# Start of two expert stages: first gathers from the routing table, weights ahead of the bias, activation table at the top

## The chip, the cores and the metric

One Trainium2 chip, one core of it. The metric is the device time of one launch in microseconds (us). Lower is better.

## What is computed

The reference runs one layer over 3125 nodes of 256 features: a layer norm, then a graph convolution over 50000 edges followed by a mixture of 64 experts, beside it a linear-attention block with its own feed-forward part, then a second layer norm and a mixture of 8 experts. Both mixtures send each token to its two best experts. Cut to what matters here:

```python
def _moe_ff(x, Wg, bg, w1, b1, w2, b2):          # E = 64, D = 256, H = 512
    logits = x @ Wg + bg
    vals, idx = jax.lax.top_k(logits, TOP_K)      # TOP_K = 2
    gates = jax.nn.softmax(vals, axis=-1)
    ...
    h1 = gelu(einsum('ecd,edh->ech', h, w1) + b1[:, None, :])
    h2 = einsum('ech,ehd->ecd', h1, w2) + b2[:, None, :]
    ...
# second mixture, E = 8: the same form
h = gelu(xf @ w1 + bb1); y = h @ w2 + bb2; acc + we[:, None] * y
```

## The kernel before

The program is a row of phases, each of which allocates its semaphores, runs one block of code on each of the five engines, and ends in a barrier of all engines. `program` (L1783) calls them: `prepare`, `graph_and_mix`, then for the 64 experts `route`, `run_experts` (named `graph_experts`) and `combine`, then `batch_norm`, then for the 8 experts `route`, `run_experts` (named `dense_experts`) and `combine`. Nothing of a phase starts before the barrier of the one ahead of it.

`route` leaves tables in SBUF: `token_of` says for each block of 128 slots, in column m, which token row each slot takes; `pair_of` says which output row it goes to; `expert_of` and `same_of` say which expert a block has and whether it is that of the block before.

`run_experts` works through the blocks. In the texts x(m) is the gathered block m, w1(m) and w2(m) its expert's two weight matrices (512 KB each), turn(m), up(m) and down(m) TensorE's three jobs on it, always in program order:

- POOL gathers x(m) by an indirect DMA of 128 rows of 1 KB (L1415) and later scatters the result (L1423). The indices of a gather stand in `x_idx`, four columns that the DVE fills by a copy from `token_of` (`stage_x`, L1453).
- SP loads an expert number into a register and issues w1(m) (L1386) and w2(m) (L1388), after waits on `up_ready` and `down_ready`. A block with the expert of the block before gets its weights by a DVE copy (L1468).
- PE transposes x(m) (turn, L1521), DVE copies it to SBUF (`keep_x`, L1449), PE multiplies by w1 (up, L1531), ACT adds the bias b1 and applies Gelu (L1499), PE multiplies by w2 (down, L1541), DVE copies the result out (L1460).
- PE's order is turn(0), turn(1), up(0), and then in a loop turn(m+2), up(m+1), down(m).

Ahead of this the bias is prepared: SP issues the load of `b1_rows` (L1379) as its first instruction, PE transposes it (L1511), DVE copies it into `b1T` (L1441). Three facts of the order around it matter. PE raises `x_turned`, `up_ready` and `down_ready` by MU = 4 (the priming that lets the first loads and gathers go, L1513) only after its bias transposes. DVE fills the first columns of `x_idx` only after it has copied `b1T`. ACT's first Gelu comes with the first real block, and so does the load of its function table.

Of the kernel before, what the change touches and what calls it, by code (L numbers as in the profile page):

```python
# [7 lines left out]
ACT = mybir.ActivationFunctionType  # L8
# [17 lines left out]
W = 128  # L26
# [1323 lines left out]
def run_experts(nc, name, r, q, experts, w1, w2, b1):  # L1350

    cut = CUTS[experts]
    E, MU, W = experts, cut.unroll, cut.wide
    names = ("b1_in b1_turned b1_kept x_turned xT_kept up_ready hidden_ready down_ready y_kept x_idx passed"
             + "".join(f" x_in{n} w1_in{n} w2_in{n}" for n in range(MU)) + " y_stored0 y_stored1")
    with phase(nc, name, names) as k:
        s, sb = k.s, k.sb
        x_in, w1_in, w2_in = ([s[f"{w}{n}"] for n in range(MU)] for w in ("x_in", "w1_in", "w2_in"))
        y_stored = [s["y_stored0"], s["y_stored1"]]
        w1s, w2s = sb("w1s", [128, MU, DC, H]), sb("w2s", [128, MU, HC, D])  # L1360
        x_idx, y_idx = sb("x_idx", [B, MU * W], I32), sb("y_idx", [B, 2 * W], I32)
        x = sb("x", [B, MU * W, D])
        xT = sb("xT", [128, 2, DC, W * B])
        hidden = sb("hidden", [128, 2, HC, W * B])
        y = sb("y", [B, 2, W, D])
        b1_rows, b1T = sb("b1_rows", [E, H]), sb("b1T", [128, HC, E])
        xT_ps = [k.banks[v][:, 0:DC * W * B] for v in range(2)]
# [8 lines left out]
        with nc.Block() as block:  # L1376
            @block.sync
            def _(sp):
                sp.dma_start(b1_rows[:], b1).then_inc(s["b1_in"], 16)  # L1379

                def fetch(m, n):
# [22 lines left out]
                sp.sem_inc(s["passed"], 1)  # L1404
                sp.wait_ge(s["b1_in"], 16)

            @block.gpsimd
            def _(pool):
                def gather(m, n):

                    pool.wait_ge(s["x_idx"], m + 1)
                    pool.wait_ge(s["x_turned"], m + 1)
                    pool.sem_inc(s["passed"], 1)
                    for w in range(W * n, W * n + W):
                        nc.gpsimd.indirect_dma_start(out=x[:, w, :], out_offset=None, in_=q.tokens[:, :],  # L1415
                                                     in_offset=bass.IndirectOffsetOnAxis(ap=x_idx[:, w:w + 1], axis=0)).then_inc(x_in[n], 16)
# [8 lines left out]
                for m in range(MU + 2):  # L1425
                    gather(m, m % MU)
                with pool.Fori(0, loop_steps(pool)) as i:
# [10 lines left out]
            @block.vector  # L1438
            def _(dve):
                dve.wait_ge(s["b1_turned"], 1)  # L1440
                nc.vector.tensor_copy(b1T[:], k.banks[7][:, 0:HC * E].rearrange("p (c e) -> p c e", c=HC)).then_inc(s["b1_kept"], 1)  # L1441
                dve.wait_ge(s["b1_kept"], 1)
                dve.sem_inc(s["xT_kept"], 2)
                dve.sem_inc(s["y_kept"], 2)

# [5 lines left out]
                def stage_x(m, n):  # L1451

                    nc.vector.tensor_copy(x_idx[:, W * n:W * n + W], q.token_of[:, ds(W * m, W)]).then_inc(s["x_idx"], 1)  # L1453
# [8 lines left out]
                def copy_weights(m, n, ready, w_in, ws, landed):  # L1462

                    if reuse:
                        with dve.If(same(dve, m) == 1):
                            dve.wait_ge(ready, m + 1)
                            dve.wait_ge(w_in[(n - 1) % MU], landed)
                            nc.vector.tensor_copy(ws[:, n], ws[:, (n - 1) % MU]).then_inc(w_in[n], 16)  # L1468
                for m in range(MU):
                    stage_x(m, m)  # L1470
                for m in range(2):
                    keep_x(m, m)
                    stage_x(m + MU, m)
                copy_weights(1, 1, s["up_ready"], w1_in, w1s, 16)
# [15 lines left out]
            def _(act):  # L1490
                act.sem_inc(s["hidden_ready"], 2)
                act.wait_ge(s["b1_kept"], 1)

# [13 lines left out]
            @block.tensor  # L1507
            def _(pe):
                pe.wait_ge(s["b1_in"], 16)
                for c in range(HC):  # L1510
                    done = nc.tensor.transpose(k.banks[7][:, c * E:(c + 1) * E], b1_rows[:, c * 128:(c + 1) * 128], r.ident[0:E, 0:E])  # L1511
                done.then_inc(s["b1_turned"], 1)
                for primed in (s["x_turned"], s["up_ready"], s["down_ready"]):  # L1513
                    pe.sem_inc(primed, MU)

# [343 lines left out]
```

## Time and profile before

| | |
|---|---|
| median of 3 runs | 1508.32 us |
| lowest and highest run | 1504.49, 1509.18 us |
| profiled execution | 1504.28 us, span 1502.6 us |
| TensorE (PE) busy | 1226.2 us, 82% of the span |
| DVE, ACT, POOL busy | 694.8, 327.9, 715.9 us |
| mean granted TensorE clock | 0.863 of full speed |
| phase `graph_experts` | first DMA issue at 735.39, next phase's at 1082.23 us |
| phase `dense_experts` | first DMA issue at 1232.49, next phase's at 1453.66 us |

Span is the profiler's time from the first to the last instruction; the execution's own time has 1.7 us around it. A phase's first and last microseconds are read from the timeline, where each row is an instruction or a run of equal ones, with the idle time of its engine ahead of it and what ended that.

### The profile page before, as it was taken

What the parts mean: (1) busy time and instruction counts of PE and PEld (TensorE: products, weight loads), DVE (VectorE), ACT (ScalarE), POOL (GpSimd) and SP (SyncE); (2) the same over time, 40 slices, a digit from 0 to 9 for tenths busy, and PEclk for the clock granted to TensorE, in tenths of its full rate; (3) what the DMA queues carried; (4) which work ended last, traced back from release to release, by engine and by line L of the source; (5) the groups of instructions that cost most, each with busy time, mean ns of one, the idle gap of its engine ahead of it and who ended that gap; (6) DMA issues with size and microseconds to landing.
All of it is one profiled execution on the core that took longest, in us unless ns stands there. A gap on an engine that the chain in (4) does not pass through costs nothing. (4 is left out here: it accounts for less than half of the span.)

```text
span 1502.6 us, 28327 instructions
## 1 busy us (share of the span) xinstructions
PE 1226.2 (82%) x7815; PEld 1042.7 (69%) x7815; DVE 694.8 (46%) x1897; ACT 327.9 (22%) x941; POOL 715.9 (48%) x701
## 2 busy tenths in 40 slices
PE   3936996898989898982599999999585729999937
PEld 3724684686878686881299989899454618999934
DVE  5652475434242423256433323333476664656527
ACT  1620110111121212020233223333113213333310
POOL 1057677777777777301145555555300005656520
PEclk9977896898999998965599999999877559999965
DMA  5075234333333333120368898787340215222436
GB/s 131 2 244 165 74 88 152 102 96 101 103 102 104 101 103 104 56 65 22 101 220 276 252 319 260 259 280 239 115 129 22 68 33 178 69 95 70 125 108 177
DMA packets 125539, 199.45 MB, mean 133 GB/s; under 512 B 18640, under 2 KB 79978, under 8 KB 125471
## 3 DMA queue, kind: packets, MB, share of 16 engines
q1 hardware_dynamic: 88291, 108.65, 23.1%
q0 software_dynamic: 32400, 83.51, 18.9%
q10 hardware_dynamic: 4780, 6.43, 1.6%
q8 instruction: 36, 0.59, 0.2%
q14 instruction: 32, 0.26, 0.1%
HBM read 166.51 MB, written 37.03 MB: 135 GB/s over the span
## 5 line engine op out<-in xcount | busy, mean ns | idle before, releaser
L626 POOL DMA_INDIRECT graph_rows<-scaled_nodes,src_idx x391 | 399.7, 1022 | 139.9 <-issue 117.9
L990 PE MATMUL graph_psum<-graph_hot,graph_rows 128*128 128x128 f32 x1568 | 204.1, 294 | 13.7 <-DVE graph_hot L715 9.3
L990 PEld LDWEIGHTS graph_psum<-graph_hot,graph_rows 128*128 128x128 f32 x1568 | 199.7, 209 | 21.3 <-DVE graph_hot L715 11.6
L1531 PE MATMUL graph_experts_psum<-graph_experts_xT,graph_experts_w1s 128*128 128x128 f32 x1360 | 168.6, 278 | 4.9 <-DMA graph_experts_w1s<-in_gnn_w 4.9
L1531 PEld LDWEIGHTS graph_experts_psum<-graph_experts_xT,graph_experts_w1s 128*128 128x128 f32 x1360 | 160.8, 194 | 6.3 <-DVE graph_experts_xT L1449 5.0
L1541 PE MATMUL graph_experts_psum<-graph_experts_w2s,graph_experts_hidden 128*128 128x256 f32 x672 | 159.0, 379 | 0.0
L1499 ACT ACTIVATE graph_experts_hidden<-graph_experts_psum,graph_experts_b1T 128x128 f32<-128x128 f32 x340 | 97.2, 369 | 222.0 <-PE graph_experts_psum L1531 222.0
L1423 POOL DMA_INDIRECT graph_pairs<-graph_experts_y,graph_experts_y_idx x84 | 85.3, 1015 | 125.6 <-DVE graph_experts_x_idx L1453 89.3
L1415 POOL DMA_INDIRECT graph_experts_x<-graph_tokens,graph_experts_x_idx x90 | 91.1, 1013 | 82.5 <-DVE graph_experts_x_idx L1453 56.3
L1541 PEld LDWEIGHTS graph_experts_psum<-graph_experts_w2s,graph_experts_hidden 128*128 128x128 f32 x672 | 121.3, 190 | 13.2 <-issue 0.2
L729 DVE TENSOR_SCALAR graph_base_bc<-graph_base_bc 128x1 f32<-128x1 f32 x49 | 7.5, 154 | 264.5 <-PE graph_psum L990 253.3
L1063 PE MATMUL graph_psum<-graph_h2T,graph_w 128*128 128x512 f32 (+1 forms) x320 | 97.8, 462 | 18.3 <-ACT graph_h2T L929 18.3
L1531 PE MATMUL dense_experts_psum<-dense_experts_xT,dense_experts_w1s 128*128 128x128 f32 x848 | 104.5, 277 | 0.2 <-DVE dense_experts_xT L1449 0.2
L1531 PEld LDWEIGHTS dense_experts_psum<-dense_experts_xT,dense_experts_w1s 128*128 128x128 f32 x848 | 99.9, 194 | 0.6 <-issue 0.6
L1541 PE MATMUL dense_experts_psum<-dense_experts_w2s,dense_experts_hidden 128*128 128x256 f32 x416 | 98.5, 380 | 0.4 <-ACT dense_experts_hidden L1499 0.4
L1063 PEld LDWEIGHTS graph_psum<-graph_h2T,graph_w 128*128 128x128 f32 x320 | 53.6, 205 | 61.7 <-issue 42.2
L1415 POOL DMA_INDIRECT dense_experts_x<-dense_tokens,dense_experts_x_idx x58 | 66.9, 1154 | 55.4 <-DVE dense_experts_x_idx L1453 38.7
L1071 PE MATMUL graph_psum<-graph_w,xnT 128*125 128x256 f32 x400 | 89.3, 380 | 4.4 <-ACT xnT L934 4.4
L1499 ACT ACTIVATE dense_experts_hidden<-dense_experts_psum,dense_experts_b1T 128x128 f32<-128x128 f32 x212 | 60.6, 369 | 132.6 <-PE dense_experts_psum L1531 132.2
L1423 POOL DMA_INDIRECT dense_pairs<-dense_experts_y,dense_experts_y_idx x52 | 54.5, 1048 | 64.4 <-DVE dense_experts_x_idx L1453 47.0
L1071 PEld LDWEIGHTS graph_psum<-graph_w,xnT 128*125 128x125 f32 x400 | 73.9, 188 | 15.7 <-ACT xnT L934 5.3
L1541 PEld LDWEIGHTS dense_experts_psum<-dense_experts_w2s,dense_experts_hidden 128*128 128x128 f32 x416 | 75.1, 190 | 8.6 <-issue 0.5
(452 smaller groups left out, 1612.9 us busy)
## 6 DMA issues: line engine op xcount, KB each, us to landing
graph_experts_w1s<-in_gnn_w SPq DMA_DIRECT2D x64, 512.0 KB
graph_experts_w2s<-in_gnn_w SPq DMA_DIRECT2D x64, 512.0 KB
graph_rows<-scaled_nodes,src_idx POOLq DMA_INDIRECT x391
graph_pairs<-graph_blank SPq DMA_DIRECT2D x1, 5600.0 KB
dense_experts_w1s<-in_ffn_W SPq DMA_DIRECT2D x8, 512.0 KB
dense_experts_w2s<-in_ffn_W SPq DMA_DIRECT2D x8, 512.0 KB
graph_combine_y<-graph_pairs SPq DMA_DIRECT2D x13, 224.0 KB
dense_combine_y<-dense_pairs SPq DMA_DIRECT2D x13, 224.0 KB
```

The costliest lines, as they stand in the source:

```text
L626: nc.gpsimd.indirect_dma_start(out=rows[:, GC * n + c, :], out_offset=None, in_=a.h_dram[:, :], in_offset=bass.IndirectOffsetOnAxis(ap=a.s ...
L729: nc.vector.tensor_scalar(base_bc[:, g:g + 1], base_bc[:, g:g + 1], float(W), None, ALU.add).then_inc(s["moved"], 1)
L990: done = nc.tensor.matmul(seg[:, c * W:(c + 1) * W], rows[:, GC * (g % RING) + e, c * 128:(c + 1) * 128], hot[:, e, :], start=e == 0, stop ...
L1063: done = nc.tensor.matmul(wide[m % 2][:, lo:hi], w1[:, c, m * 128:(m + 1) * 128], h2T[:, c, lo:hi], start=c == 0, stop=c == DC - 1)
L1071: done = nc.tensor.matmul(slot[u][0:T, :], hidden[:, m, u * T:(u + 1) * T], w2[:, m, :], start=m == 0, stop=m == FC - 1)
L1415: nc.gpsimd.indirect_dma_start(out=x[:, w, :], out_offset=None, in_=q.tokens[:, :], in_offset=bass.IndirectOffsetOnAxis(ap=x_idx[:, w:w + ...
L1423: nc.gpsimd.indirect_dma_start(out=q.pairs[:, :], in_=y[:, v, w, :], in_offset=None, bounds_check=2 * N - 1, oob_is_err=False, out_offset= ...
L1499: done = nc.scalar.activation(hidden[:, v, j, :], up_ps[v][:, j * W * B:(j + 1) * W * B], ACT.Gelu, bias=b1T[:, j, ds(e, 1)])
L1531: done = nc.tensor.matmul(up_ps[v][:, j * W * B:(j + 1) * W * B], w1s[:, n, c, j * 128:(j + 1) * 128], xT[:, v, c, :], start=c == 0, stop= ...
L1541: done = nc.tensor.matmul(down_ps[v][:, w * D:(w + 1) * D], hidden[:, v, j, w * B:(w + 1) * B], w2s[:, n, j, :], start=j == 0, stop=j == H ...
```

## The change

In both `run_experts` phases:

1. The first six gathers (m = 0 to 5) take their indices from `token_of` itself. The DVE copies into `x_idx` for these six blocks are gone; the waits of later gathers count from the first copy that is left.
2. The load of the bias rows leaves ACT's queue as ACT's first instruction after a semaphore increment; it was the first on SP. SP begins with the register load for the first weights.
3. PE raises the three priming semaphores ahead of its bias transposes; DVE raises `xT_kept` and `y_kept` ahead of its wait for them.
4. ACT applies Gelu to one column of zeros right after the bias load is issued, which brings the table load with it.

```diff
@@ sync
-                sp.dma_start(b1_rows[:], b1).then_inc(s["b1_in"], 16)
...
-                sp.wait_ge(s["b1_in"], 16)
@@ gpsimd
+                def gather_first(m):
+                    if m >= MU:
+                        pool.wait_ge(s["x_turned"], m + 1)
+                    for w in range(W):
+                        nc.gpsimd.indirect_dma_start(out=x[:, W * (m % MU) + w, :], out_offset=None, in_=q.tokens[:, :],
+                                                     in_offset=bass.IndirectOffsetOnAxis(ap=q.token_of[:, W * m + w:W * m + w + 1], axis=0)).then_inc(x_in[m % MU], 16)
                 def gather(m, n):
-                    pool.wait_ge(s["x_idx"], m + 1)
+                    pool.wait_ge(s["x_idx"], m - (MU + 1))
...
                 for m in range(MU + 2):
-                    gather(m, m % MU)
+                    gather_first(m)
@@ vector
+                dve.sem_inc(s["xT_kept"], 2)
+                dve.sem_inc(s["y_kept"], 2)
                 dve.wait_ge(s["b1_turned"], 1)
                 nc.vector.tensor_copy(b1T[:], ...).then_inc(s["b1_kept"], 1)
                 dve.wait_ge(s["b1_kept"], 1)
-                dve.sem_inc(s["xT_kept"], 2)
-                dve.sem_inc(s["y_kept"], 2)
...
-                for m in range(MU):
-                    stage_x(m, m)
                 for m in range(2):
                     keep_x(m, m)
-                    stage_x(m + MU, m)
@@ scalar
                 act.sem_inc(s["hidden_ready"], 2)
+                act.dma_start(b1_rows[:], b1).then_inc(s["b1_in"], 16)
+                nc.scalar.activation(gelu_of_zero[:], r.zeros[:, 0:1], ACT.Gelu)
                 act.wait_ge(s["b1_kept"], 1)
@@ tensor
+                for primed in (s["x_turned"], s["up_ready"], s["down_ready"]):
+                    pe.sem_inc(primed, MU)
                 pe.wait_ge(s["b1_in"], 16)
...
-                for primed in (s["x_turned"], s["up_ready"], s["down_ready"]):
-                    pe.sem_inc(primed, MU)
```

The instruction order shows where this stands on the engines. Line numbers of the changed kernel are its own. SP at the entry of `graph_experts`, before:

```order
L1377 UNCONDITIONAL_BRANCH
L1379 DMA graph_experts_b_rows<-in_gnn_b 64x512
L1371 TENSOR_LOAD graph_expert_of
L1371 ISA x2
L1386 ISA
L1386 DMA graph_experts_w1s<-in_gnn_w 128x2x512
L1388 DMA graph_experts_w2s<-in_gnn_w 128x4x256
```

SP at the same place in the changed kernel:

```order
L1378 UNCONDITIONAL_BRANCH
L1372 TENSOR_LOAD graph_expert_of
L1372 ISA x2
L1385 ISA
L1385 DMA graph_experts_w1s<-in_gnn_w 128x2x512
L1387 DMA graph_experts_w2s<-in_gnn_w 128x4x256
```

The bias load (`b_rows`) is gone from SP, and one register load stands ahead of the first weights, as before. ACT at the same entry, before:

```order
L1489 UNCONDITIONAL_BRANCH
L1371 TENSOR_LOAD graph_expert_of
L1371 ISA x2
L1499 ISA
L1499 ACT_TABLE_LOAD
L1499 ACTIVATE graph_experts_hidden<-graph_experts_psum,graph_experts_b1T 128x128
```

ACT in the changed kernel:

```order
L1491 UNCONDITIONAL_BRANCH
L1494 DMA graph_experts_b_rows<-in_gnn_b 64x512
L1495 ACT_TABLE_LOAD
L1495 ACTIVATE graph_experts_gelu_of_zero<-zeros 128x1
L1372 TENSOR_LOAD graph_expert_of
L1372 ISA x2
L1503 ISA
L1503 ACTIVATE graph_experts_hidden<-graph_experts_psum,graph_experts_b1T 128x128
```

The table load has moved from the first block's Gelu to the entry, behind the bias DMA; there is still one in each phase. DVE at the entry, before:

```order
L1438 UNCONDITIONAL_BRANCH
L1441 COPY graph_experts_b1T<-graph_experts_psum 128x256
L1453 COPY graph_experts_x_idx<-graph_token_of 128x1 x4
L1449 COPY graph_experts_xT<-graph_experts_psum 128x256
L1453 COPY graph_experts_x_idx<-graph_token_of 128x1
L1449 COPY graph_experts_xT<-graph_experts_psum 128x256
L1453 COPY graph_experts_x_idx<-graph_token_of 128x1
```

DVE in the changed kernel:

```order
L1442 UNCONDITIONAL_BRANCH
L1446 COPY graph_experts_b1T<-graph_experts_psum 128x256
L1454 COPY graph_experts_xT<-graph_experts_psum 128x256 x2
```

The six index copies, four of which stood between the bias copy and POOL's first gather, are gone.

## Rows read from the trace of the kernel before

**Rows 1.** Waits in `graph_experts`, 744 to 1085: waiter, releaser, us, times, longest.

```profile
PE graph_experts_psum L1531 <- DMA graph_experts_w1s<-in_gnn_w: 4.9, 5, 2.0
```

**Rows 2.** Waits of SP's DMA queue, 730 to 1085, same columns.

```profile
SPq L1388 <- PE graph_experts_psum L1541: 126.4, 61, 4.9
```

**Rows 3.** Stretches of `graph_experts`: busy time by engine, granted clock, DMA share, GB/s.

```profile
748.00:752.00 4.00, 4.00 (x21) 4.00 (x20) 0.65 (x3) 0.62 (x1) 0.94 (x1) 0.50 0.87 295
752.00:756.00 4.00, 3.96 (x26) 3.54 (x26) 0.41 (x4) 2.95 (x9) 0.94 (x1) 0.94 0.64 202
...
770.00:800.00 30.00, 30.00 (x211) 27.94 (x210) 10.56 (x37) 9.27 (x34) 16.52 (x17) 1.00 0.86 275
```

**Rows 4.** Timeline, entry of `graph_experts`: start us, us, engine, line, operation, idle before.

```profile
735.39 0.57 SPq L1379 DMA_DIRECT2D graph_experts_b_rows<-in_gnn_b  x1
737.93 0.69 PE L1511 MATMUL graph_experts_psum<-ident,graph_experts_b_rows 64*128 64x64 f32 x4 [7.30 <-DMA graph_experts_b_rows<-in_gnn_b]
738.33 0.42 SPq L1386 DMA_DIRECT2D graph_experts_w1s<-in_gnn_w  x1
...
739.32 0.34 DVE L1453 COPY graph_experts_x_idx<-graph_token_of 128x1 int32<-128x1 int32 x4 [0.24 <-DVE graph_experts_b1T L1441]
740.32 0.97 POOL L1415 DMA_INDIRECT graph_experts_x<-graph_tokens,graph_experts_x_idx  x1 [50.18 <-DVE graph_experts_x_idx L1453]
741.59 0.95 POOL L1415 DMA_INDIRECT graph_experts_x<-graph_tokens,graph_experts_x_idx  x1 [0.30 <-issue]
741.60 0.38 SPq L1386 DMA_DIRECT2D graph_experts_w1s<-in_gnn_w  x1
...
744.16 0.69 PE L1521 MATMUL graph_experts_psum<-ident,graph_experts_x 128*128 128x128 f32 x2 [5.54 <-DMA graph_experts_x<-graph_tokens,graph_experts_x_idx]
...
747.16 0.69 PE L1521 MATMUL graph_experts_psum<-ident,graph_experts_x 128*128 128x128 f32 x2 [2.31 <-DMA graph_experts_x<-graph_tokens,graph_experts_x_idx]
747.43 3.54 PEld L1531 LDWEIGHTS graph_experts_psum<-graph_experts_xT,graph_experts_w1s 128*128 128x128 f32 x16
...
751.38 1.28 ACT L1499 ACT_TABLE_LOAD   x1 [22.50 <-PE graph_experts_psum L1531]
...
752.68 1.14 ACT L1499 ACTIVATE graph_experts_hidden<-graph_experts_psum,graph_experts_b1T 128x128 f32<-128x128 f32 x4
...
753.93 1.59 PEld L1541 LDWEIGHTS graph_experts_psum<-graph_experts_w2s,graph_experts_hidden 128*128 128x128 f32 x8 [0.20 <-issue]
```

**Rows 5.** Timeline behind the barrier ahead of `graph_and_mix`, same columns.

```profile
92.29 0.91 DVE L852 MEMSET graph_dst_n<- 49x1024 int32 x1 [11.51 <-PEq L85]
92.77 1.11 POOL L626 DMA_INDIRECT graph_rows<-scaled_nodes,src_idx  x1 [12.31 <-POOLq L85]
```

**Rows 6.** Timeline, entry of `dense_experts`, same columns.

```profile
1232.49 0.30 SPq L1379 DMA_DIRECT2D dense_experts_b_rows<-in_ffn_b  x1
...
1234.50 0.42 SPq L1386 DMA_DIRECT2D dense_experts_w1s<-in_ffn_W  x1
...
1236.23 0.97 POOL L1415 DMA_INDIRECT dense_experts_x<-dense_tokens,dense_experts_x_idx  x1 [35.15 <-DVE dense_experts_x_idx L1453]
1237.51 0.94 POOL L1415 DMA_INDIRECT dense_experts_x<-dense_tokens,dense_experts_x_idx  x1 [0.30 <-issue]
...
1240.45 1.12 PE L1521 MATMUL dense_experts_psum<-ident,dense_experts_x 128*128 128x128 f32 x4 [5.74 <-DMA dense_experts_x<-dense_tokens,dense_experts_x_idx]
...
1241.71 2.94 PEld L1531 LDWEIGHTS dense_experts_psum<-dense_experts_xT,dense_experts_w1s 128*128 128x128 f32 x16 [0.55 <-issue]
...
1247.55 1.96 PE L1541 MATMUL dense_experts_psum<-dense_experts_w2s,dense_experts_hidden 128*128 128x256 f32 x8 [0.39 <-ACT dense_experts_hidden L1499]
```

**Rows 7.** DMA queues, 1238 to 1239: packets, MB, share of 16 engines' time.

```profile
q1 hardware_dynamic: 341, 0.34, 96.7%
q0 software_dynamic: 12, 0.05, 12.7%
```

**Rows 8.** DMA queues, 1239 to 1240, same columns.

```profile
q0 software_dynamic: 76, 0.21, 66.0%
q1 hardware_dynamic: 90, 0.10, 48.3%
```

More of the change, by code:

```diff
@@ L1365, in run_experts @@
         y = sb("y", [B, 2, W, D])
+        gelu_of_zero = sb("gelu_of_zero", [128, 1])
         b1_rows, b1T = sb("b1_rows", [E, H]), sb("b1T", [128, HC, E])
```

## The prediction

> **What bounds the kernel now.** The change touches two phases at their entry only, so the question is whether time saved there reaches their end. I read the waits of `graph_experts` first. Once it runs, TensorE waits for a DMA only five times, for 4.9 us in all [rows 1], while SP's queue, which issues the weights, waits for TensorE's down 61 times, 126.4 us in all [rows 2]: the weights are paced by TensorE, not the other way round. The stretches say the same: from 770 to 800 us PE is busy for all 30.00 us, at full clock [rows 3]. These 211 matmuls make 8.1 blocks of 26 (turn 2, up 16, down 8 as the trace counts them), 3.70 us a block. So the phase lasts as long as its entry takes, and then blocks times 3.7 us; a first up that starts earlier moves everything behind it by as much.
>
> The timeline of the entry shows what the entry waits for [rows 4]. The bias leaves at 735.39 and PE turns it at 737.93, 2.54 us later. SP's first weights leave at 738.33, right behind, since they wait for PE's priming. DVE copies the indices at 739.32, behind the bias copy; POOL's first gather starts at 740.32. PE then waits twice for gathers: turn(0) starts at 744.16, 3.84 us after its gather's start, turn(1) at 747.16, 5.57 us after its own (741.59). Up(0) loads its weights to the array at 747.43 without a wait for w1(0). The chain is bias, transposes, bias copy, index copy, gather 1, turn(1), up(0); the last wait in it is for x(1).
>
> **The gathers.** They lose their index copies and with them the whole bias chain ahead. What is left ahead of them is the barrier. POOL has shown how soon it starts there: at an earlier barrier DVE began at 92.29 and POOL's first gather at 92.77, 0.48 us later [rows 5]. I put the barrier's end at the first DMA issue of the phase, 735.39. So the first gather starts at 735.87, 4.45 us earlier, and the second 1.27 us behind it (741.59 less 740.32), at 737.14. Bounds: not before 735.39, and not later than 740.32.
>
> How long x(1) then takes to land isn't given by one row, since the traffic around it changes. From above, it is the 5.57 us of now, when both gathers ran into the stream of weights. From below, `dense_experts` [rows 6]: its second gather started at 1237.51, and its four transposes run in one piece from 1240.45 for 1.12 us, so x(1) was there by their middle, 1241.01: 3.5 us. I take the middle, 4.5 us, because the gathers now start ahead of the weights instead of behind them. x(1) lands at 741.64, up(0) follows 0.27 us later as now (747.16 to 747.43), at 741.9: **5.5 us earlier in graph_experts**, 4.4 with the upper value, 6.5 with the lower.
>
> In `dense_experts` the first gather moves from 1236.23 to 1232.49 + 0.48 = 1232.97, and with the same 3.5 us for the second the rest keeps its distance: **3.3 us earlier** [rows 6].
>
> **The weights.** SP keeps one register load ahead of w1(0). From w1(0) at 738.33 to w1(1) at 741.60 it does two issues and three register loads; less the first issue's 0.42 that leaves at most 0.95 us for each load [rows 4]. So w1(0) leaves by 736.3, 2.0 us earlier, in the dense phase by 1233.4, 1.1 us earlier. w1(0) has never been waited for here, so its landing is only bounded: at most 9.1 us from issue in the graph phase (738.33 to 747.43), at most 7.2 in the dense one (1234.50 to 1241.71). The queues say more: from 1238 to 1239 SP's queue (q1) had 96.7% of the DMA engines' time and the gathers' (q0) 12.7% [rows 7], and in the next microsecond q1 fell to 48.3% and q0 rose to 66.0% [rows 8]. That is the end of w1(0) and w2(0), together 1.05 MB, about 1239.3, or 4.8 us after w1(0) left, with w1(0) in the first part. So w1(0) lands at 736.3 + 4.8 = 741.1 at the latest in the graph phase, 0.5 us ahead of x(1), and I let it cost nothing; the cover is thin. w1(1) follows at 736.3 + 3.27 = 739.6 and is wanted only after up(0), 3.6 us on; it has more slack than w1(0).
>
> These same rows show a cost of weights that leave earlier: while q1 is full the gathers hardly move. It is why I keep 4.5 us rather than 3.5 in the graph phase. The Trainium skill, "DMA: Bandwidth & Descriptors", section on queues, rings and completion order, says each DMA engine takes turns between its queues a packet at a time; these rows agree in that both queues move at once and differ from even turns, 341 packets against 12.
>
> **The bias.** It leaves from ACT at the barrier's end as it did from SP. After 2.54 us it is there at 737.9, its transposes end 0.69 us later at 738.6. x(0) lands at 735.87 + 3.84 = 739.7 by this phase's own value, so 1.1 us of slack hide the bias; past that each microsecond of a late bias moves turn(0), but x(1) has another 1.9 us. I put nothing on it.
>
> **The table load.** It takes 1.28 us, and the Gelu starts 0.02 us behind its end [rows 4]. Almost all of it lay under turn(2) and up(1). What was seen of it is the idle time of the first down: 0.20 us in the graph phase, 0.39 in the dense one [rows 6]. Both go: **0.6 us**. In its new place it ends about 735.39 + 0.57 + 1.28 = 737.2, nine microseconds ahead of its use; the added Gelu of one column, bounded above by a quarter of 1.14 us, is hidden there too. The removed index copies (0.34 us for four) cost DVE nothing now.
>
> **The sum.** 5.5 + 3.3 + 0.6 = 9.4 us. The profiled execution took 1504.28 us (span 1502.6) and would take 1494.9. It lay near the fastest of the runs; against their median of 1508.32 the forecast is **1498.9 us**. With x(1) at either bound the gain is 8.3 or 10.4 us.
>
> **Rivals.**
> 1. The gathers land as into empty queues. For it: they now start before the weights, and the bias, also 128 KB, needed 2.54 us. x(1) would land at 739.7, and then w1(0), the first half of the 4.8 us of weight traffic, sets up(0), between 738.7 and 741.1; at 740.3 the gain is 7.1 us, in the dense phase one more than now, 4.3; with the table 12.0, or 1496.3 us. Against it: the gather's own instruction takes 0.97 us of that time, and no gather in these rows landed in under 3.5. The Trainium skill, "DMA: Bandwidth & Descriptors", anatomy of one DMA, fits 2.0 us and bytes over 436 GB/s for such a DMA, which is 2.3 us as an estimate from that page; the rows' 3.84 and 5.57 are above it.
> 2. w1(0) becomes the last wait. With its 7.2 us bound the gains are 3.9 and 1.1, with the table 5.6: 1502.7 us. With 9.1 in the graph phase they are 2.0 and 1.1, in all 3.7: 1504.6 us. Against it: the queue rows above.
> 3. The clock. PE ran at 0.50, the 1.2 GHz level, from 748 to 752 and at 0.94 in the four microseconds behind [rows 3]; the weight loads of up(0) took 3.54 us there. If PE is kept waiting between its first jobs, so that the low level lasts a block longer, that block costs up to 3.7 us more. One block leaves 5.7 us: 1502.6. **This is the way to slower**: four such blocks in the two phases cost 14.8, net 5.4 us slower, 1513.7 us; below four it doesn't decide. For it: the jobs do wait for DMAs at the entry. Against it: they waited before too, and the level rose within five microseconds or so of up(0)'s start, with PE busy all the time.
> 4. It doesn't do what it says: POOL starts late behind the barrier, or the DVE's bias copy still holds turn(0)'s copy back, and the stage starts within 2 us of the old time in each phase: 1504 to 1508 us. Against it: nothing but the barrier precedes POOL's first gather in its code.
>
> **How the numbers follow.** A change within 0.3%, 4.5 us, can't be told from none; the three runs spread over 4.7. The forecast has 0.62, rival 1 0.12, rival 2 0.10, rival 3 0.10 (of it 0.04 for slower), rival 4 0.06. Faster by over 0.3% are the forecast except 0.03 for the scatter of the runs, rival 1, four tenths of rival 2 and three of rival 3: 0.78. Slower 0.05 with a hundredth for the scatter, the rest, 0.17, the same. The range is 1493 to 1505 us: from a little under rival 1 to the worse end of rival 2. The forecast's own range is 1496 to 1501.
>
> **What would show it.** POOL's first gather within 1 us of the first DMA issue of each phase; w1(0) within 1 us of it; between the first DMA issue and up(0) about 6.5 us in `graph_experts` (now 12.0) and 5.9 in `dense_experts` (now 9.2); PE's last wait ahead of up(0) still on x(1); no table load ahead of the first real Gelu; 3.7 us a block from then on. It is wrong if up(0) waits for w1(0), if either gather takes over 5.6 us, or if the phases, from first issue to next phase, are not shorter by about 5.7 and 3.7 us.

## The result and the profile after

The changed kernel ran in 1498.26 us (median of 5, 1496.32 to 1499.79) against 1506.92 us before (median of 5 with the three shown above); the ratio is 0.9944, with a 95% interval of 0.9933 to 0.9955. That is 8.4 us faster, 6.8 to 10.1 by the interval. The forecast was 1498.9 us. A second comparison of the same two kernels (below) gave 0.9957 [0.9945, 0.997], 6.5 us.

The profiled execution took 1498.18 us, its span 1496.5 us against 1502.6. Its entry of `graph_experts`, in the timeline (start us, us, engine, line, operation, idle before), answers to [rows 4]:

```profile
734.27 0.53 ACTq L1494 DMA_DIRECT2D graph_experts_b_rows<-in_gnn_b  x1
734.83 1.28 ACT L1495 ACT_TABLE_LOAD   x1 [7.17 <-PEq L85]
734.84 0.97 POOL L1411 DMA_INDIRECT graph_experts_x<-graph_tokens,graph_token_of  x1 [45.93 <-POOLq L85]
735.16 0.42 SPq L1385 DMA_DIRECT2D graph_experts_w1s<-in_gnn_w  x1
...
736.12 0.94 POOL L1411 DMA_INDIRECT graph_experts_x<-graph_tokens,graph_token_of  x1 [0.30 <-issue]
...
736.74 0.68 PE L1517 MATMUL graph_experts_psum<-ident,graph_experts_b_rows 64*128 64x64 f32 x4 [7.33 <-DMA graph_experts_b_rows<-in_gnn_b]
...
738.43 0.37 SPq L1385 DMA_DIRECT2D graph_experts_w1s<-in_gnn_w  x1
...
740.46 0.69 PE L1525 MATMUL graph_experts_psum<-ident,graph_experts_x 128*128 128x128 f32 x2 [3.03 <-DMA graph_experts_x<-graph_tokens,graph_token_of]
...
742.48 0.69 PE L1525 MATMUL graph_experts_psum<-ident,graph_experts_x 128*128 128x128 f32 x2 [1.33 <-DMA graph_experts_x<-graph_tokens,graph_token_of]
742.75 3.54 PEld L1535 LDWEIGHTS graph_experts_psum<-graph_experts_xT,graph_experts_w1s 128*128 128x128 f32 x16
...
747.43 2.22 PE L1535 MATMUL graph_experts_psum<-graph_experts_xT,graph_experts_w1s 128*128 128x128 f32 x16 [0.42 <-DMA graph_experts_w1s<-in_gnn_w]
```

Everything in the texts below is counted from the phase's first DMA issue, here 734.27. POOL's first gather starts 0.57 us behind it (4.93 before), w1(0) leaves at 0.89 (2.94 before). But turn(0) starts at 6.19, 5.62 us after its gather's start (3.84 before), and turn(1) at 8.21, 6.36 us after its own (5.57 before). Up(0) loads at 8.48, against 12.04 before: 3.56 us earlier. The entry of `dense_experts`, which answers to [rows 6]:

```profile
1228.26 0.30 ACTq L1494 DMA_DIRECT2D dense_experts_b_rows<-in_ffn_b  x1
...
1228.89 0.98 POOL L1411 DMA_INDIRECT dense_experts_x<-dense_tokens,dense_token_of  x1 [32.11 <-POOLq L85]
1229.09 0.42 SPq L1385 DMA_DIRECT2D dense_experts_w1s<-in_ffn_W  x1
...
1230.17 0.95 POOL L1411 DMA_INDIRECT dense_experts_x<-dense_tokens,dense_token_of  x1 [0.30 <-issue]
...
1233.47 0.69 PE L1525 MATMUL dense_experts_psum<-ident,dense_experts_x 128*128 128x128 f32 x2 [3.01 <-DMA dense_experts_x<-dense_tokens,dense_token_of]
...
1235.33 0.69 PE L1525 MATMUL dense_experts_psum<-ident,dense_experts_x 128*128 128x128 f32 x2 [1.17 <-DMA dense_experts_x<-dense_tokens,dense_token_of]
1235.60 3.54 PEld L1535 LDWEIGHTS dense_experts_psum<-dense_experts_xT,dense_experts_w1s 128*128 128x128 f32 x16
```

Up(0) loads at 7.34, against 9.22: 1.88 us earlier. x(1) took 5.16 us from its gather's start to turn(1). Where the gathers were meanwhile, the DMA queues of `graph_experts` show (packets, MB, share of the engines' time; q1 is SP's, q0 POOL's). From 738 to 739:

```profile
q1 hardware_dynamic: 147, 0.24, 63.0%
q0 software_dynamic: 41, 0.12, 36.3%
```

From 739 to 740:

```profile
q1 hardware_dynamic: 339, 0.35, 97.8%
q0 software_dynamic: 5, 0.01, 2.3%
```

From 740 to 741, the same kernel:

```profile
q0 software_dynamic: 70, 0.20, 78.6%
q1 hardware_dynamic: 148, 0.14, 42.1%
```

This is the pattern of [rows 7, 8]: in the microsecond in which q1 fills the engines the gathers hardly move, and they go on when it lets up. By 739 q0 had moved about one gather of 128 KB, and by 740 q1 had moved 0.90 MB of the 1.05 MB of w1(0) and w2(0). That it was x(1) which stood still from 739 to 740 is inferred from these amounts, since the queues don't name a tile.

From its first issue to the next phase's, `graph_experts` takes 342.67 us (734.27 to 1076.94) against 346.84, `dense_experts` 219.10 (1228.26 to 1447.36) against 221.17: 4.2 and 2.1 us less. Together that is 6.2 us; the two profiled executions differ by 6.1.

### The profile page after: what moved, and what is told of

The parts are those of the page before. It is cut to its first block and busy times, and to the rows that moved or that the text cites. A ratio compares the mean times of both kernels' runs of the same rounds, so it can differ in the third digit from the quotient of the medians.

```text
span 1496.5 us, 28371 instructions
## 1 busy us (share of the span) xinstructions
PE 1225.4 (82%) x7815; PEld 1041.1 (70%) x7815; DVE 694.4 (46%) x1885; ACT 328.5 (22%) x943; POOL 714.5 (48%) x701
## 5 line engine op out<-in xcount | busy, mean ns | idle before, releaser
L1420 POOL DMA_INDIRECT graph_experts_x<-graph_tokens,graph_experts_x_idx x84 | 85.3, 1016 | 29.3 <-issue 25.0
L1465 DVE COPY graph_experts_y<-graph_experts_psum 128x256 f32<-128x256 f32 x84 | 35.7, 424 | 91.0 <-PE graph_experts_psum L1545 91.0
```

Of the source, the lines that this page charges most:

```text
L1465: nc.vector.tensor_copy(y[:, v].rearrange("p w d -> p (w d)"), down_ps[v]).then_inc(s["y_kept"], 1)
```

## Experiments

All runs are read by the same marks. *x(1)* is the time from the start of its gather to the start of turn(1) where PE waited for it. *up(3)* is the start of block 3's up: by then the entry's waits are over in most runs and PE goes at its steady rate, so it tells what the entry cost. Times are from the phase's first DMA issue. Each is read from one profile of its run; x(1) and up(3) of the graph phase differed by 0.8 and 0.4 us between two profiles of the changed kernel. For the two original kernels up(3) starts at 24.33 and 20.81 us (before) and 20.90 and 18.71 us (changed), in the graph and the dense phase.

### One part at a time

**The gathers alone.** The kernel before with `gather_first` and without the six index copies (cut to what matters):

```diff
--- the kernel before
+++ this
@@ gpsimd
...
                 for m in range(MU + 2):
-                    gather(m, m % MU)
+                    gather_first(m)
@@ vector
-                for m in range(MU):
-                    stage_x(m, m)
...
-                    stage_x(m + MU, m)
```

> The kernel before with one part of the change: the first six gathers read the routing table; bias, weights and table load stay where they were. Theory A (the early gathers give the gain, and the early weights take part of it back by filling the DMA queues): the first gather starts 0.5 to 0.6 us after the phase's first DMA issue and, with no weights out before 2.9 us, lands within 4 us of its start (5.6 in the changed kernel); up(0) starts 7.5 to 8.5 us after the first issue in graph_experts (12.0 before, 8.5 in the changed kernel), and the kernel is 5 to 8 us faster than before, about as fast as the changed one. Theory B (the early weights are needed for the gain, since without them w1(0) is the last wait): up(0) starts only at 10 us, waiting for w1(0), and the gain is 2 to 4 us.

Ratio 0.996 [0.9943, 0.9976], 6.0 us. Turn(0) starts at 3.83 and turn(1) at 5.77: x(1) took 3.84 us, not 6.36. Its timeline:

```profile
736.11 0.97 POOL L1413 DMA_INDIRECT graph_experts_x<-graph_tokens,graph_token_of  x1 [45.91 <-POOLq L85]
737.38 0.95 POOL L1413 DMA_INDIRECT graph_experts_x<-graph_tokens,graph_token_of  x1 [0.30 <-issue]
...
738.32 0.43 SPq L1386 DMA_DIRECT2D graph_experts_w1s<-in_gnn_w  x1
...
741.22 0.69 PE L1525 MATMUL graph_experts_psum<-ident,graph_experts_x 128*128 128x128 f32 x2 [1.28 <-DMA graph_experts_x<-graph_tokens,graph_token_of]
...
742.65 3.50 PE L1535 MATMUL graph_experts_psum<-graph_experts_xT,graph_experts_w1s 128*128 128x128 f32 x16 [0.74 <-DMA graph_experts_w1s<-in_gnn_w]
```

Here w1(0) is the last wait, by 0.74 us, 4.3 us after it left. Up(0) starts at 7.20, 1.5 us sooner than in the changed kernel (8.69), though the weights leave two microseconds later. Up(1) then waits 1.64 us for w1(1), and up(3) starts at 20.12 in the graph phase and 19.84 in the dense one. In the graph phase that is 0.8 us sooner than in the changed kernel, in the dense one 1.1 later. Most of the gain is here; theory B, that it needs the early weights, fell.

**All but the gathers.** The changed kernel with the old `gather` and `stage_x`, in their old places.

> The changed kernel with the gathers as they were before (indices copied by the DVE behind the bias); weights, bias and table load stay early. Theory A: the gathers still start about 5 us after the first issue, now wholly behind the weights; up(0) at 11 to 12.5 us in graph_experts, gain of the kernel 0 to 1 us, what the table load gives. Theory B: the weights are what counts; gain 3 to 5 us.

Ratio 1.0001 [0.9981, 1.002]: no gain seen, within 3 us either way. The gathers start at 4.70 us, behind w1(0) at 0.90, and turn(1) starts at 11.80. Up(3) starts at 23.79 in the graph phase, 0.5 us earlier than before, and at 21.73 in the dense one, 0.9 later. Weights that leave early, and a table load at the entry, show no gain while the gathers leave late.

**The table load late.** The changed kernel without its Gelu of one column.

```diff
--- the changed kernel
+++ this
@@ scalar
-                nc.scalar.activation(gelu_of_zero[:], r.zeros[:, 0:1], ACT.Gelu)
```

> The changed kernel without its Gelu of one column, so that the table load stands at the first real Gelu again. As forecast, the load is hidden by turn(2) and up(1) but for some tenths of a microsecond: the first down starts 0.2 to 0.5 us later behind up(0) than in the changed kernel in each phase (6.4 and 5.4 us there), and the kernel is within 1 us of the changed one, 7 to 9 us faster than before. Rival: the whole 1.28 us of a load shows in each phase; then it is 2.6 us slower than the changed one, gain 5 to 6.

Ratio 0.9973 [0.996, 0.9986], against 0.9957 [0.9945, 0.997] for the changed kernel measured beside it. The intervals overlap, so the times alone don't tell the two apart; the entries do. The expected 0.2 to 0.5 us came in neither phase. In the graph phase nothing is lost (up(3) at 20.89 against 20.90). In the dense one the first down starts at 13.83 instead of 13.03, and up(3) 0.87 us later; the rival's 1.28 us in each phase didn't come either. The timeline of `dense_experts`:

```profile
1241.73 1.28 ACT L1501 ACT_TABLE_LOAD   x1 [16.20 <-PE dense_experts_psum L1533]
1241.84 2.10 PE L1533 MATMUL dense_experts_psum<-dense_experts_xT,dense_experts_w1s 128*128 128x128 f32 x16
...
1243.03 1.15 ACT L1501 ACTIVATE dense_experts_hidden<-dense_experts_psum,dense_experts_b1T 128x128 f32<-128x128 f32 x4
1244.32 1.97 PE L1543 MATMUL dense_experts_psum<-dense_experts_w2s,dense_experts_hidden 128*128 128x256 f32 x8 [0.38 <-ACT dense_experts_hidden L1501]
```

The down waits visibly only 0.38 us; the rest is up(1), which takes 2.10 us here and 1.95 in the changed kernel, and the down's weight loads, which the late Gelu keeps from running ahead under the end of up(1).

### What slows the gathers

**Weights late.** The changed kernel with the priming of the two weight semaphores back behind the bias transposes:

```diff
--- the changed kernel
+++ this
@@ tensor
-                for primed in (s["x_turned"], s["up_ready"], s["down_ready"]):
-                    pe.sem_inc(primed, MU)
+                pe.sem_inc(s["x_turned"], MU)
...
                 done.then_inc(s["b1_turned"], 1)
+                for primed in (s["up_ready"], s["down_ready"]):
+                    pe.sem_inc(primed, MU)
```

> The changed kernel with only the priming of the two weight semaphores moved back behind the bias transposes, so that w1(0) leaves about 2.9 us after the first issue instead of 0.9; gathers, bias and table load stay early. Theory A (the weights slow the gathers): x(0) lands in 3 to 4 us (5.6 in the changed kernel) and x(1) in under 4.5 (6.4); turn(1) starts by 6.5 us after the first issue in graph_experts (8.2); up(0) then waits for w1(0), if that takes more than 4 us, and starts at 7 to 8.5 us, no later than in the changed kernel. Theory C (a gather that starts right behind the barrier or reads the wide table is slow by itself): x(0) still takes 5.6 us.

Ratio 0.9943 [0.9923, 0.9962].

```profile
734.86 0.95 POOL L1411 DMA_INDIRECT graph_experts_x<-graph_tokens,graph_token_of  x1 [0.30 <-issue]
...
735.83 0.42 SPq L1385 DMA_DIRECT2D graph_experts_w1s<-in_gnn_w  x1
...
738.35 0.69 PE L1526 MATMUL graph_experts_psum<-ident,graph_experts_x 128*128 128x128 f32 x2 [1.17 <-DMA graph_experts_x<-graph_tokens,graph_token_of]
...
739.79 3.66 PE L1536 MATMUL graph_experts_psum<-graph_experts_xT,graph_experts_w1s 128*128 128x128 f32 x16 [0.75 <-DMA graph_experts_w1s<-in_gnn_w]
```

x(0) takes 2.89 us, so theory C fell here already. x(1) takes 3.49 us (734.86 to 738.35), w1(0) leaves at 2.82 and is waited for until 6.78. Up(3) starts at 19.61 in the graph phase, 1.3 us sooner than in the changed kernel, and at 19.08 in the dense one, 0.4 later. There w1(0) leaves at 1.82, since the smaller bias lands sooner, and x(1) takes 5.41 us.

**Weights behind both turns.** As in the run above, but with the same two increments behind turn(1).

> The changed kernel with the weights held until PE has done turn(1): a measurement of the gathers with nothing but the bias beside them, and of w1(0) with only gathers beside it. Theory A: x(0) lands 3.0 to 3.5 us after its start and x(1) within 4; turn(1) starts by 5.5 us after the first issue. Theory C: x(0) takes 5.6 us all the same. Either way up(0) waits for w1(0) for the first time, and shows how long 512 KB take to land: 3.5 to 4.5 us; up(0) at 9 to 10 us in graph_experts, so the kernel is 0 to 2 us slower than the changed one.

With only the bias beside them x(0) takes 2.94 us and x(1) 3.06 in the graph phase, 2.80 and 2.79 in the dense one; theory C, a gather slow by itself, is out. The line that shows a weight matrix from issue to landing (issued at 740.78 in this run):

```profile
745.03 2.29 PE L1534 MATMUL graph_experts_psum<-graph_experts_xT,graph_experts_w1s 128*128 128x128 f32 x9 [3.82 <-DMA graph_experts_w1s<-in_gnn_w]
```

4.25 us, and 4.36 in the dense phase. Ratio 0.9972 [0.9957, 0.9987]: up(0) starts at 9.41 and 9.29 us, the latter later than in the kernel before. Up(3) starts at 20.96 and 21.56.

### Other orders of the weights

**The second matrix held** until turn(0) is done, by one more wait on SP ahead of w2(0) (in short):

```diff
--- the changed kernel
+++ this
@@ sync
-                fetch(0, 0)
+                w1(0); sp.wait_ge(s["x_turned"], MU + 1); w2(0)      # w1(0), w2(0): their issues as in fetch
```

> The changed kernel with one wait more on SP: w2(0), and with it all weights behind it, leaves only when PE has done turn(0). Theory A (what slows x(0) and x(1) is the amount of weight traffic in the queues while they wait, 1 MB within 1.5 us of the barrier): with half of it x(0) lands in 3.0 to 4.5 us (5.6 in the changed kernel) and x(1) in 3.5 to 4.5 (6.4), up(0) starts at 5.5 to 7 us after the first issue (8.5). But w1(1) leaves only about 7 us after it and takes 4 us, so up(1) waits for it for 0 to 1.5 us; the first down starts at 13 to 14.5 us in graph_experts (15.1), 11 to 12 in dense_experts (12.9). Gain over before 9 to 11 us. Rival D (one matrix in the queue slows the gathers as much as two, since packets of 2 and 1 KB merely take turns): x(1) still takes over 5.5 us and up(0) stays at 8 us or more.

Ratio 0.9974 [0.9958, 0.999]. x(0) takes 4.56 us in both phases, and both turns run in one piece:

```profile
740.08 1.45 PE L1530 MATMUL graph_experts_psum<-ident,graph_experts_x 128*128 128x128 f32 x4 [1.79 <-DMA graph_experts_x<-graph_tokens,graph_token_of]
```

Up(0) starts at 6.50 us, and rival D fell: one matrix in the queue slows the gathers less than two. The expected gain of 9 to 11 us came out at 3.9. In the graph phase w1(1) leaves at 8.62, up(1) waits for it for 3.34 us, and up(3) starts at 22.91. In the dense one, where block 1 has block 0's expert and needs no second matrix, it starts at 18.37, 0.3 us sooner than in the changed kernel.

**In order of need:** w1(0), w1(1), then w2(0) behind turn(0), then w2(1).

> The changed kernel with the first block's turn of SP written out: w1(0), then w1(1), then w2(0) once PE has done turn(0), then w2(1), and on as before. Theory A: x(0) lands in 3.0 to 4.5 us, x(1) in 3.5 to 5, up(0) at 5.5 to 6.5 us after the first issue in graph_experts (8.5 in the changed kernel), up(1) without a wait, the first down at 12 to 13 us (15.1); in dense_experts up(0) at 5.5 to 6.5 (7.3) and the first down at 11 to 12 (12.9). That is 3 to 5 us better than the changed kernel, a gain over before of 11 to 14 us. Rival D: up(0) stays at 8 us or more, gain 7 to 9.

Ratio 0.9963 [0.9949, 0.9977], 5.6 us where 11 to 14 were expected, and no gain over the changed kernel. Up(0) starts at 7.67 and the first down at 12.67 (15.22 in the changed kernel), as hoped for, but w1(2) leaves only at 9.46 and up(2) waits for it until 16.44. Up(3) starts at 20.27 and 18.43: of 2.5 us won at the first down 0.6 is left.

**Registers first:** the three register loads of the first two blocks, then all four matrices back to back (in short):

```diff
--- the changed kernel
+++ this
@@ sync
-                fetch(0, 0)
+                e0, e1, again = expert(sp, 0), expert(sp, 1), same(sp, 1)
+                w1(0); if again == 0: w1(1); w2(0); if again == 0: w2(1)
```

> The changed kernel with SP's first part written out another way: the three register loads that its first two blocks need come first, then w1(0), w1(1), w2(0), w2(1) leave back to back, and it goes on as before. w1(0) so leaves about 2.5 us after the phase's first issue (0.9 in the changed kernel, 2.8 with the priming moved back), w1(1) at 3.0 (4.2 and 6.1). If the gathers are slowed by weights that leave within two microseconds behind them and hardly by later ones, x(1) lands as with the late priming, by 5.5 us, up(0) waits for w1(0) and starts at 6.5 to 7 us, and up(1) doesn't wait (with the late priming 1.4 us): block 3's up, up(3), starts at 18.3 to 19.5 us in graph_experts (20.9 in the changed kernel, 19.6 with the late priming) and at 17.8 to 18.8 in dense_experts (18.7); 1 to 3 us better than the changed kernel, gain over before 7 to 10 us. Rival: four matrices in the queue at once make w1(0) land late, in 6 us or more instead of 4; then up(0) starts at 8.5 or later and nothing is won over the changed kernel.

Ratio 0.9964 [0.9951, 0.9977]. The register loads were quicker than assumed, w1(0) left at 1.99 us, and x(1) took 6.03 us; turn(1), expected by 5.5 us, came at 7.88. Up(3) starts at 21.07 and 18.49. No gain; the rival's late up(0) (8.36) came, but by x(1), not by w1(0).

**Registers first and weights late:** the two edits together.

> Registers first as in the run before, and the priming of the weight semaphores moved back behind the bias transposes, so that w1(0) leaves at 2.8 to 2.9 us after the phase's first issue instead of 2.0, w1(1), w2(0), w2(1) behind it. If it is the distance between the gathers' start and the weights that counts, x(1) lands within 3.5 to 4 us of its start, as it did when w1(0) left at 2.8 (6.0 when it left at 2.0): turn(1) by 5.9 us, up(0) waits for w1(0) and starts at 6.5 to 7.5 us, up(1) waits under 1 us, up(3) at 18.3 to 19.8 in graph_experts (21.1 in the changed kernel) and 18.2 to 19.1 in dense_experts (18.7); gain over before 8 to 11 us. Rival: four matrices at once slow x(1) and w1(0) whenever they leave; then up(0) starts at 8 us or later and up(3) at 20.5 or later.

Ratio 0.9953 [0.9938, 0.9969]. Now w1(0) leaves at 2.72 us in the graph phase, and x(1) takes 4.03 us with the same four matrices queued. The two turns(1), in the run before and in this one:

```profile
743.35 0.69 PE L1537 MATMUL graph_experts_psum<-ident,graph_experts_x 128*128 128x128 f32 x2 [3.66 <-DMA graph_experts_x<-graph_tokens,graph_token_of]
```

```profile
745.43 0.69 PE L1538 MATMUL graph_experts_psum<-ident,graph_experts_x 128*128 128x128 f32 x2 [1.64 <-DMA graph_experts_x<-graph_tokens,graph_token_of]
```

They are 7.88 and 5.88 us behind the first issues (735.47 and 739.55): the distance decides, as expected. Up(0) starts at 7.17, but up(2) waits 1.29 us and up(3) 0.50 us for their weights, and up(3) starts at 21.11, not by 19.8. In the dense phase the late priming holds nothing back: w1(0) leaves at 1.95 us in both runs, x(1) takes 4.69 and 4.74 us, and up(3) starts at 18.49 and 18.55.

**The same with w2(0) behind turn(1):**

> As the run beside it, but w2(0) and all that follows it leave only when PE has done turn(1): between 2.8 us and about 6 us after the first issue only w1(0) and w1(1) are in the queue. x(1) lands within 3.5 us of its start, w1(0) within 4 us of its own, up(0) at 6.5 to 7 us, up(1) without a wait at 10.3 to 10.8; w1(2) leaves at about 7.5 to 8 us and takes 5 to 7, so up(2) waits 0 to 1 us; up(3) at 18.2 to 19.5 in graph_experts, 17.9 to 18.6 in dense_experts; gain over before 9 to 11 us, 1.5 to 3 better than the changed kernel. If holding w2 back costs later what it gives at first, up(2) or the first down waits over 1.5 us and up(3) is at 20 us or more.

Ratio 0.9965 [0.9949, 0.9981]. x(1) 3.89 us, up(0) at 7.16, up(1) at 10.67 without a wait, up(3) at 19.48 in the graph phase. In the dense phase up(3) starts at 19.05, with a wait of 0.41 us for its own weights. The gain, 5.3 us, is again short of the 9 to 11 expected. None of these orders beats the changed kernel by more than the intervals.

### The two kernels again

> The changed kernel itself once more, for the scatter of its entries and of its time. Both phases together were 6.2 us shorter in its profile while its median was 8.7 us lower. If the difference is scatter outside the two phases, this pair gives a gain of 5 to 9 us, its entries come out within 0.5 us of those seen (up(0) at 8.5 and 7.3 us after the first issue), and the rest of the span differs by a microsecond or two.

Ratio 0.9957 [0.9945, 0.997]; the profiled execution took 1501.87 us. The dense entry comes out within 0.05 us at up(3). In the graph phase turn(1) starts at 9.00 instead of 8.21, so x(1) took 7.15 us, and up(3) starts at 21.27. But the phase as a whole takes 347.74 us, 5.1 longer than in the first profile. The waits of its PE between 744 and 1085 us (waiter, releaser, us, times, longest), first in the first profile of the changed kernel:

```profile
PE graph_experts_psum L1535 <- DMA graph_experts_w1s<-in_gnn_w: 2.9, 6, 1.2
```

and in the second:

```profile
PE graph_experts_psum L1535 <- DMA graph_experts_w1s<-in_gnn_w: 8.0, 6, 2.2
```

> The kernel before once more, for the scatter of its entries and of graph_experts as a whole. Its entries should come out within 0.5 us of those seen (up(0) at 12.3 and 9.2 us after the first issue), as the entries of the changed kernel did but for 0.8 us; graph_experts as a whole (346.8 us seen) may differ by up to 5 us, as it did between two profiles of the changed kernel (342.7 and 347.7), with TensorE's waits for w1 (4.9 us seen) making up the difference. If it doesn't differ, the 5 us belong to the changed kernel alone.

Ratio 0.9992 [0.9976, 1.0008]. x(1) took 6.15 us in the graph phase (5.57 the first time). Up(0) loads at 12.68 (12.04 the first time) and up(3) starts at 24.96 and 20.54. The graph phase takes 345.25 us, the dense one 220.88; the wait in question, in this run:

```profile
PE graph_experts_psum L1531 <- DMA graph_experts_w1s<-in_gnn_w: 2.0, 2, 1.8
```

So these waits, 2.9 against 8.0 us, are as large as the whole difference of 5.1 us between the two profiles of the changed kernel. They often come at about the same places (near 840, 876, 985 and 1052 us) with lengths that change from run to run. The dense phase has next to none and repeats within 0.3 us.

### The marks side by side

Put in the order of when w1(0) leaves, the runs with early gathers read:

| run, phase | w1(0) leaves, us | x(1), us | up(3), us |
|---|---|---|---|
| changed, dense | 0.83 | 5.16 | 18.71 |
| changed again, dense | 0.83 | 5.17 | 18.76 |
| table late, dense | 0.84 | 5.11 | 19.58 |
| changed, graph | 0.89 | 6.36 | 20.90 |
| in order of need, graph | 0.89 | 5.33 | 20.27 |
| changed again, graph | 0.90 | 7.15 | 21.27 |
| table late, graph | 0.90 | 6.17 | 20.89 |
| weights late, dense | 1.82 | 5.41 | 19.08 |
| registers first, dense | 1.95 | 4.69 | 18.49 |
| registers first and late, dense | 1.95 | 4.74 | 18.55 |
| gathers alone, dense | 1.96 | 5.29 | 19.84 |
| w2(0) behind turn(1), dense | 1.96 | 4.40 | 19.05 |
| registers first, graph | 1.99 | 6.03 | 21.07 |
| registers first and late, graph | 2.72 | 4.03 | 21.11 |
| w2(0) behind turn(1), graph | 2.72 | 3.89 | 19.48 |
| weights late, graph | 2.82 | 3.49 | 19.61 |
| gathers alone, graph | 2.87 | 3.84 | 20.12 |
| behind both turns, dense | 4.93 | 2.79 | 21.56 |
| behind both turns, graph | 5.16 | 3.06 | 20.96 |

The second gather starts at 1.85 to 1.99 us in all of them. (The run with the second matrix held, and the dense phase in order of need, are not in the table, since their two turns ran in one piece.) With w1(0) leaving by 2.0 us and a second matrix by 2.8 it takes 4.7 to 7.2 us. With w1(0) at 1.96 us and no second matrix near it takes 4.4. With the first leaving at 2.7 us or later it takes 2.8 to 4.0. The graph phase alone shows the same step, from 5.3 and more to 4.0 and less. Up(3) doesn't follow x(1): weights held back longer are waited for later.

## Why the prediction was right in its total, and where it was not

**The forecast time** held: 1498.9 against 1498.26 us, a gain of 8.4 us measured where 9.4 was forecast. Its parts did not add up that way. With both profiles of each kernel the entries' up(3) gained 3.6 us in the graph phase (means 24.65 and 21.09) and 1.9 in the dense one (20.68 and 18.74), 5.5 in all, not 9.4. So the closeness of the forecast to the measured time is luck in part. It was counted down from a median of 1508.32 us, which two more runs brought to 1506.92, and the second comparison gave a gain of 6.5 us.

**The step that failed is the landing of x(1).** The prediction took 4.5 us in the graph phase, "because the gathers now start ahead of the weights instead of behind them", and 3.5 in the dense one, with 5.57 as the upper bound. Measured were 6.36 and 7.15, and 5.16. The start of POOL was right (0.57 and 0.63 us behind the first issue; 0.48 forecast), so nearly the whole miss of the entries is here: up(0) at 8.48 and 7.34 us instead of 6.5 and 5.9. The premise was false for x(1) by the prediction's own times: it let w1(0) leave by 736.3 and the second gather start only at 737.14. Measured, the first gather had a lead of 0.3 us over w1(0), and the second started 1.0 us behind w1(0) and 0.4 us behind w2(0). x(0), put at 3.84 us, took 5.62, since both matrices were in the queue before its packets were through. The bounds came from gathers that met the weight stream at other moments. The dense 3.5 us belonged to a gather that started three microseconds after w1(0) had left, 1.8 us before the end of its megabyte as the prediction had read it (1239.3); moved to the front it didn't keep that value. And the upper bound was one profile's value: the kernel before, profiled again, took 6.15 us. The rows that show the queues [rows 7, 8] had been read right as "the gathers hardly move", and were then only used to choose the middle of the bounds instead of to widen them. The late-weights run shows it from the other side: with w1(0) at 2.82 us x(1) needs 3.49.

**Weights.** Their times of leaving were right (0.89 and 0.83; at most 0.95 forecast), and w1(0) didn't become the last wait in the changed kernel. But w1(1), said to have more slack, was waited for by up(1), for 0.42 and 0.17 us in the graph phase. That the weights cost nothing was wrong: they are what slowed x(1). And all but the gathers gave no gain, 1.0001. Two of the three signs that the prediction had named as making it wrong came true: "either gather takes over 5.6 us", and the phases were shorter by 4.2 and 2.1 us instead of about 5.7 and 3.7.

**The bias** cost nothing, as forecast: it was turned at 2.47 us, 2.5 forecast, well ahead of x(0).

**The table load** was forecast at 0.6 us, 0.2 and 0.4. By the run without the early load it gives 0.0 in the graph phase and 0.87 in the dense one, from one profile of each phase. The idle time in the profile (0.39) showed only the part of the delay that stood as a wait.

**Carried through.** A steady PE kept what the entry gave in the dense phase: 2.10 us at up(3) and 2.07 off the phase in the first pair of profiles, 1.78 and 1.79 in the second. In the graph phase the forecast leaned on [rows 1] as small waits. They are, but they vary from 2.0 to 8.0 us between executions, more than the entry gained there. Between the second profiles of the two kernels that phase came out 2.5 us longer in the changed kernel.

**The rivals.** Gathers into empty queues: not so, and even with only the bias beside them they took 2.8 to 3.1 us, not 2.54. The clock: up(0)'s loads in the dense phase took 3.54 us in place of 2.94 [rows 6], half a microsecond given back, since the rise to the high level (2.4 GHz) came later within that job. In the kernel before the granted clock was 0.50 from 1240 to 1244 us and 0.99 in the microsecond behind, up(0) having started at 1241.74. In the changed kernel it was 0.50 from 1234 to 1239 and 0.83 in the microsecond behind, up(0) having started at 1235.81. No block more ran at the low level (1.2 GHz). The way to slower didn't come. Rival 4 is excluded by POOL's start.

**Open:** the entries give 5.5 us, the two comparisons 8.4 [6.8, 10.1] and 6.5 [4.5, 8.3]. The second interval holds 5.5, the first doesn't. The late waits in `graph_experts` scatter by more than the difference, but they don't point to a further gain. From 25 us after the first issue to 340 us they come to 2.5 to 7.9 us in the eleven profiles with early gathers, mean 5.0, and to 2.0 to 4.9 us in the three with late gathers, mean 3.6. Where the first comparison's other microseconds come from isn't shown.

## What to carry to other kernels

When a transfer is moved forward, ask not only what it leaves behind but what now moves with it: here the two small gathers that PE needed first started 0.3 us ahead of a megabyte of weights and 1.0 us behind its start, and took up to 1.8 us longer than before. Weights two microseconds later gave the sooner first up. A duration that a row shows for a transfer belongs to the traffic around it; at another distance to the big transfers it is another number, and the bound should be taken from the most crowded moment the change can create. To judge an entry, read a mark in the steady part, not the first wait: holding weights back won 2.5 us at the first down and had given back 2 by the fourth block.

## What the runs showed of the hardware

- A gather of 128 rows of 1 KB took 2.8 to 3.1 us from the start of POOL's instruction to PE's start with only a bias load beside it (weights behind both turns), and up to 7.15 us beside 512 KB loads on SP's queue (the changed kernel again).
- A load of 512 KB was there after 4.25 us with no weights ahead of it, another 0.5 us behind it and two more from 3.3 us on (w1(0), weights behind both turns). w1(1) of the changed kernel left at 738.43 and PE waited for it until 747.43, 9.0 us; with the weights late it took 5.95 us (739.10 to 745.05). In both w1(0) and w2(0) had left 3.3 and 2.7 us ahead of it, and w2(1), w1(2) and w2(2) 0.5, 2.5 and 3.0 us behind it. So SP's queue alone doesn't explain the difference; what does is open.
- The Gelu started 0.02 us after its table load's end. The Trainium skill, "ScalarE: Activation LUTs", section "What ACT_TABLE_LOAD costs", gives the load 1283 ns, with which the rows' 1.28 us agree, and about 1380 ns more for a drain, which no row here shows: with the table late, the first Gelu of the dense phase, at 1243.03, stands 1.30 us after the load's start at 1241.73. ACT had been idle ahead of it in each case.
